# Row maxima of the second attention taken straight from PSUM, with the exponentials reading the bank

## The chip, the cores and the metric

The kernel runs on one core of a Trainium2 chip, in float32. The metric is the device time of one launch in microseconds, the median of several runs. The engines are named as the profile names them: PE (TensorE, matrix products and transposes), DVE (VectorE), ACT (ScalarE), POOL (GpSimd), SP (the queue that issues the DMAs).

## The reference, cut to what matters

32 sequences of 256 rows of 512 (`x`), each with a context of 256 rows of 256. Two cross attentions in a row; the second is the one that the change touches:

```python
def _L0_xattn_ref(emb, latent, ...):          # softmax over the query axis, then LayerNorm
    w = softmax(einsum('bte,bme->btm', emb @ Wq + bq, latent @ Wk + bk) * scale, axis=1)
    x = einsum('btm,bme->bte', w, latent @ Wv + bv) + emb
    return (x - mean(x)) * rsqrt(var(x) + EPS) * gamma + beta

def _L1_xattn_ref(query, key, ...):           # softmax over the key axis
    Q, K, V = query @ Wq + bq, key @ Wk + bk, key @ Wv + bv
    weights = softmax(einsum('bqh,bkh->bqk', Q, K) * scale, axis=-1)
    return query + einsum('bqk,bkh->bqh', weights, V) @ Wo + bo
```

The kernel folds the projections: the scores are `n Wqk c^T` with one product matrix `Wqk`, and what the biases add is a term per column (taken into `y1`) and a term per row, `r1` plus a constant `s`. A term that is the same along a whole row of scores cancels in the second softmax, as `exp(a + t - (m + t)) = exp(a - m)`.

## The kernel before, in words

The 32 sequences are handled in 16 pairs. A pair has J = 4 blocks of 128 rows (two per sequence); a sequence's scores are 256 x 256 and fill one PSUM bank as 128 partitions x 512 (RT = 2 blocks of 128 rows, side by side). Every product is made of three passes in the fp32r type (high by high, high by low, low by high), so each tile that comes out of PE is read twice: ACT rounds it to its high part, DVE subtracts to get the low part (`low`, L795, whose row is L801 or L803).

The work is software pipelined by hand. `run` (L283) calls `iteration` 17 times per engine: number 0 by itself, 14 in a hardware loop of seven turns, then number 15 (`before_last`) and number 16 (`last`). One iteration does the first attention and the norm of its own pair (`it.front`) and the second attention of the pair before (`it.back`). Each of the five engines has its own instruction list in a fixed order; they meet through semaphores only. Each PSUM bank has a pair, `filled[b]` (PE is done) and `emptied[b]` (the readers are done); `BANK` gives the bank of each tile. The tiles `s1` (scores of the second attention, one bank for each of the sequences b = 0 and b = 1) lie in banks 2 and 3, which next take `pr` 3 and `pc` 1.

The order around the change, in an iteration with both halves:

- PE: `scores1` (L516) fills `s1` 0 and `s1` 1; then the output products `pr` 0 and `pr` 1 of the first attention; then `transpose_probs` (L556) for b = 0 and b = 1, which needs the exponentials, four transposes each into bank `pt`; then `pr` 2, `pc` 0, `pr` 3, `pc` 1 (`pc` needs both parts of `pt`) and the products `out` 0 to 3 (`out` 0 and 1 need `pc_lo` 0, `out` 2 and 3 need `pc_lo` 1). The next iteration begins with transposes of its inputs.
- DVE: the low part of `wc` 1, then `maxima1` (L942), then `norm_and_output` (L983): `add` 0, `statistics` 0, `add` 1, low parts of `pt` 0 and 1, `statistics` 1, the reciprocal of the row sums (`rinv1`, L1029), `add` 2, `aggregate` 0 (which gives `var_eps`, L1003), `statistics` 2, low part of `pc` 0, `normalise` 0 and 1 (L1007), `add` 3, `statistics` 3, low part of `pc` 1.
- ACT: four `bias_of_rows` (L710), then `softmax1` (L698): for each b two exponentials of 128 x 256 with their row sums; then the high parts of `pt`, and `sum_x_products` (L726) and the high parts of `pc` in turn.
- POOL: four `add_bias` (L1198), two `add_beta` (L1214), `x_products` 0 and 1 (L1170), `rstds` (L1177, waits for `var_eps`), `x_products` 2 and 3. All read and write SBUF.

`maxima1` before: `r1s = r1 + s` once; then per b two instructions that read half a bank, add `r1s`, write the result to `E1` in SBUF and take its maximum as they go, and one small instruction that negates the two maxima (`neg1`). ACT then turns `E1` into exponentials in place, with `neg1` as bias. The bank is given back by DVE, and the exponentials are announced by `exp1_ready`.

Of the kernel before, what the change touches and what calls it, by code (L numbers as in the profile page):

```python
# [29 lines left out]
ALU = mybir.AluOpType  # L30
ACT = mybir.ActivationFunctionType
AX_X = mybir.AxisListType.X
P = 128
BANKS = 8
LOWEST = -3.4028235e38
# [35 lines left out]
BANK = place_banks()  # L71
# [57 lines left out]
def two_cross_attentions(nc, x, ctx, wq0, bq0, wk0, bk0, wv0, bv0, gamma, beta,  # L129
                         wq1, bq1, wk1, bk1, wv1, bv1, wo1, bo1, out):  # L130
    S, T, D = x.shape
    M, C = ctx.shape[1:]
    PAIRS = S // 2
    KD, KC = D // P, C // P
    J = 2 * T // P
    RT, RM = T // P, M // P
# [7 lines left out]
    with ExitStack() as whole:  # L144
        def sb(name, shape, dt=F32, scope=whole):
            return scope.enter_context(nc.sbuf_tensor(name, shape, dt))
# [4 lines left out]
        def sem(name):  # L151
            return whole.enter_context(nc.semaphore(name))
# [11 lines left out]
        ccol = [t[:, KD:KD + KC + 1] for t in terms]  # L164
# [21 lines left out]
        bias = [prod[0][:], prod[1][:], bias2[:], RB[:]]  # L186
        x_prod = [E0[:, n].rearrange("p m t -> p (m t)") for n in range(2)]
        mx0, neg0, sum0, rinv0 = (sb(n, [P, J]) for n in ("mx0", "neg0", "sum0", "rinv0"))
        r1, r1s, top1, neg1, sum1, rinv1 = (sb(n, [P, J]) for n in ("r1", "r1s", "top1", "neg1", "sum1", "rinv1"))
        stats = sb("stats", [P, J, 6])  # L190
        mv = sb("mv", [P, J, 2])
        var_eps = sb("var_eps", [P, J])
# [17 lines left out]
        with ExitStack() as stage1:  # L210
# [18 lines left out]
        E1 = sb("e1", [P, 2, RT, M])  # L229
# [3 lines left out]
        emptied = [sem(f"emptied{b}") for b in range(BANKS)]  # L233
# [19 lines left out]
        var_ready, rstd_ready, n_ready = sem("var_ready"), sem("rstd_ready"), sem("n_ready")  # L253
        prod_ready, r1_ready = sem("prod_ready"), sem("r1_ready")
        x_prod_ready = sem("x_prod_ready")
        r1s_ready, top1_ready, neg1_ready, exp1_ready, rinv1_ready = (sem("r1s_ready"), sem("top1_ready"),
                                                                      sem("neg1_ready"), sem("exp1_ready"),
                                                                      sem("rinv1_ready"))
        scaled_ready, resid_ready = sem("scaled_ready"), sem("resid_ready")

        block = whole.enter_context(nc.Block())
# [1 line left out]
        def at(tile):  # L263
            return psum[BANK[tile]]

        def wait_filled(eng, it, name, k=0):
            eng.wait_ge(filled[BANK[name, k]], it.fill((name, k)))

        def wait_emptied(eng, it, name, k=0):
            eng.wait_ge(emptied[BANK[name, k]], it.fill((name, k)))  # L270
# [96 lines left out]
        def _(pe):  # L367
# [186 lines left out]
                    "rs")  # L554

            def transpose_probs(it, b):  # L556
                pe.wait_ge(exp1_ready, it.times(2, b - 1))
                transposes(it, "pt", b, [E1[:, b, tt, mt * P:(mt + 1) * P] for mt in range(RM) for tt in range(RT)])

            def apply(it, name, j, source, left, right):  # L560
# [64 lines left out]
        def _(act):  # L625
# [72 lines left out]
            def softmax1(it):  # L698
                for b in range(2):
                    act.wait_ge(neg1_ready, it.times(2, b - 1))  # L700
                    for tt in range(RT):
                        q = b * RT + tt
                        e = act.activation(E1[:, b, tt, :], E1[:, b, tt, :], ACT.Exp,
                                           bias=neg1[:, q:q + 1], accum_out=sum1[:, q:q + 1])
                    e.then_inc(exp1_ready, 1)

            def bias_of_rows(it, j):

# [20 lines left out]
            def iteration(it):  # L729
# [40 lines left out]
                if it.back:  # L770
                    softmax1(it)
# [20 lines left out]
        def _(dve):  # L792
# [149 lines left out]
            def maxima1(it):  # L942


                dve.wait_ge(r1_ready, it.times(J, 0))
                dve.tensor_scalar(r1s[:], r1[:], ccol[1][:, KC:KC + 1], None, ALU.add).then_inc(r1s_ready, 1)
                for b in range(2):
                    wait_filled(dve, it, "s1", b)
                    if b == 0:
                        dve.wait_ge(r1s_ready, it.times(1, 0))  # L950
                    for tt in range(RT):
                        q = b * RT + tt
                        i = dve.tensor_scalar(E1[:, b, tt, :], at(("s1", b))[:, tt * M:(tt + 1) * M],
                                              r1s[:, q:q + 1], LOWEST, ALU.add, ALU.max, accum_out=top1[:, q:q + 1])
                        i.then_inc(*((emptied[BANK["s1", b]], 1) if tt == RT - 1 else (top1_ready, 1)))

                    dve.wait_ge(top1_ready, it.times(2, b - 1))
                    wait_emptied(dve, it, "s1", b)
                    q = slice(b * RT, (b + 1) * RT)
                    dve.tensor_scalar(neg1[:, q], top1[:, q], -1.0, None, ALU.mult).then_inc(neg1_ready, 1)  # L960

            def normalise0(it):
                for b in range(2):
# [19 lines left out]
            def norm_and_output(it):  # L983


                xn = XN[it.parity]

                def add(j):
                    wait_filled(dve, it, "pr", j)
                    dve.wait_ge(x_biased, it.times(J, j + 1))  # L990
                    dve.tensor_tensor(xn[:, j, :], at(("pr", j))[:], xn[:, j, :], ALU.add)\  # L991
                       .then_inc(emptied[BANK["pr", j]], 1)

                def statistics(j):
                    wait_emptied(dve, it, "pr", j)
                    dve.bn_stats(stats[:, j, :], xn[:, j, :]).then_inc(stats_ready, 1)  # L996

                def aggregate(b):
                    for j in range(b * RT, (b + 1) * RT):
                        dve.bn_aggr(mv[:, j, :], stats[:, j, :]).then_inc(mv_ready, 1)  # L1000
                    dve.wait_ge(mv_ready, it.times(J, (b + 1) * RT))
                    q = slice(b * RT, (b + 1) * RT)
                    dve.tensor_scalar(var_eps[:, q], mv[:, q, 1], EPS, None, ALU.add).then_inc(var_ready, 1)  # L1003

                def normalise(j):
                    dve.wait_ge(rstd_ready, it.times(2, j // RT + 1))
                    dve.tensor_scalar(N[:, j, :], xn[:, j, :], mv[:, j, 0:1], rstd[:, j:j + 1], ALU.subtract,  # L1007
                                      ALU.mult).then_inc(n_ready, 1)

                def cut_pc(b):  # L1010
                    low(it, "pc", b, halves(PC[1], b), halves(PC[0], b), per=2, back=1)

                def cut_pt(b):
                    low(it, "pt", b, halves(PT[1], b), halves(PT[0], b), per=2, back=1)

                if it.front:
                    add(0)
                    statistics(0)
                    add(1)
                if it.back:  # L1020
                    cut_pt(0)
                    cut_pt(1)
                if it.front:
                    statistics(1)
                if it.back:
                    dve.wait_ge(exp1_ready, it.times(2, 0))
                    if it.last:
                        wait_emptied(dve, it, "late", 3)
                    dve.reciprocal(rinv1[:], sum1[:]).then_inc(rinv1_ready, 1)  # L1029
                if it.front:  # L1030
                    dve.wait_ge(stats_ready, it.times(J, RT))
                    add(2)
                    aggregate(0)
                    statistics(2)
                if it.back:
                    cut_pc(0)
                if it.front:

                    if it.back:
                        wait_filled(dve, it, "nT", KD - 1)  # L1040
                        dve.wait_ge(scaled_ready, it.times(J, 0))
                    normalise(0)
                    normalise(1)
                    add(3)
                    statistics(3)
                if it.before_last:

                    dve.wait_ge(stats_ready, it.times(J, J))
                    aggregate(1)
                if it.back:  # L1050
                    cut_pc(1)
                if it.before_last:
                    normalise(2)
                    normalise(3)
                if it.back:
                    dve.wait_ge(rinv1_ready, it.times(1, 0))
                    output(it, 0)
                    if it.front and not it.before_last:
                        dve.wait_ge(stats_ready, it.times(J, J))
                    output(it, 1)  # L1060
                if it.front and not it.before_last:
                    if not it.back:
                        dve.wait_ge(stats_ready, it.times(J, J))
                    aggregate(1)
                    if not it.back:
                        finish_beta(it)
                if it.back and not it.before_last:
                    output(it, 2)
                if it.front and not it.before_last:
                    normalise(2)  # L1070
                    normalise(3)
                if it.back and not it.before_last:
                    output(it, 3)
# [205 lines left out]
```

## Time and profile before

| what | value |
|---|---|
| median of 3 runs | 721.17 us (719.84 to 721.45) |
| profiled execution, its own time | 719.84 us |
| its span, first to last instruction | 717.8 us, 12706 instructions |
| PE busy | 687.4 us, 96% of the span |
| DVE busy | 597.1 us, 83% |
| POOL busy | 489.5 us, 68% |
| ACT busy | 426.6 us, 59% |

Shares are of the span. The profiled execution's own time is 2.0 us above its span; this part lies ahead of the first instruction and behind the last. The profile's chain of waits, followed back from the last instruction, gives PE 74%, DVE 19%, POOL 3%, ACT 1% of the span.

### The profile page before, as it was taken

Reading aid. Unit: us, or ns where it says so; the run is one execution under the profiler, and the core shown is the slowest. Engines: PE = TensorE matmul, PEld = TensorE weight load, DVE = VectorE, ACT = ScalarE, POOL = GpSimd, SP = SyncE. Lnnn points to the kernel's source line nnn. Section 1 sums busy time; section 2 is a strip of 40 time slices with the busy share of each in tenths; the row PEclk is TensorE's granted clock in tenths of the full one; section 3 lists DMA queues with packets and bytes.
Section 4 is the critical chain, followed back from the end, with each engine's and each line's share of the span. In section 5 each row is a group of like instructions: output and inputs, shape, how many; then the busy total and the mean of one; then the engine's idle time right before and its main releaser. Section 6 shows DMA issues by size and latency. Waiting matters only on the chain.

```text
span 717.8 us, 12706 instructions
## 1 busy us (share of the span) xinstructions
PE 687.4 (96%) x4107; PEld 596.5 (83%) x4107; DVE 597.1 (83%) x1362; ACT 426.6 (59%) x1009; POOL 489.5 (68%) x391
## 2 busy tenths in 40 slices
PE   8997999999999999999999999999999999999987
PEld 6875978988797898879788887978888798888876
DVE  4898698897979789797978879797887979798865
ACT  2644747657484765748476574847557484756632
POOL 0177776948486795848678584858868485886753
PEclk9998999999999999999999999999999999999999
DMA  8802004040210404021040403004040300301003
GB/s 287 299 1 64 25 1 147 2 146 0 79 67 0 146 0 146 0 95 51 0 146 0 146 0 114 32 7 139 0 146 0 126 21 25 121 0 59 1 0 118
DMA packets 30336, 49.50 MB, mean 69 GB/s; under 512 B 2160, under 2 KB 10352, under 8 KB 30320
## 3 DMA queue, kind: packets, MB, share of 16 engines
q1 hardware_dynamic: 30320, 49.29, 20.5%
q8 instruction: 9, 0.15, 0.1%
q14 instruction: 7, 0.06, 0.0%
HBM read 32.51 MB, written 16.78 MB: 69 GB/s over the span
## 4 chain that ended last, share of the span: by engine, by line
PE 74%; DVE 19%; issue 3%; POOL 3%; DMA 1%; ACT 1%; SPq 0%; DVEq 0%; POOLq 0%
PE bank L385 61%; PE bank L392 12%; DVE n L1007 6%; DVE stats L996 3%; DVE pc_lo L803 2%; DVE var_eps L1003 2%; DVE x_odd L991 1%; DVE x_even L991 1%; PE bank L405 1%; POOL x_even L1198 1%; DMA wk_sb<-in_L_xattn_Wk_dram 1%; DVE rb L918 1%; DVE n L827 1%; POOL wq_sb L1158 1%; POOL wq_sb L1154 1%
## 5 line engine op out<-in xcount | busy, mean ns | idle before, releaser
L1185 POOL TENSOR_TENSOR prod<-n,u_b 128x512 f32<-128x512 f32 x64 | 81.6, 1296 | 5.9 <-ACT prod L716 5.9
L801 DVE SCALAR_TENSOR_TENSOR y_lo<-bank,terms,y_hi 128x512 fp32r<-128x512 f32 x64 | 45.6, 749 | 37.1 <-ACT y_hi L630 37.1
L1214 POOL TENSOR_TENSOR r<-r,beta_b 128x512 f32<-128x512 f32 x60 | 76.3, 1300 | 0.0
L1207 POOL TENSOR_TENSOR r<-n,gamma_b 128x512 f32<-128x512 f32 x60 | 75.6, 1288 | 0.0
L632 ACT ACTIVATE xT_hi<-bank 128x512 fp32r<-128x512 f32 x64 | 33.0, 605 | 70.5 <-PE bank L392 70.5
L630 ACT ACTIVATE y_hi<-bank,terms 128x512 fp32r<-128x512 f32 x64 | 42.0, 679 | 52.0 <-PE bank L385 51.9
L385 PE MATMUL bank<-wvo_hi,pc_hi 128*128 128x512 f32 x128 | 52.2, 408 | 15.8 <-DVE pc_lo L803 15.8
L1177 POOL TENSOR_TENSOR rstd<-var_eps,minus_half 128x2 f32<-128x2 f32 x32 | 22.3, 697 | 62.1 <-DVE var_eps L1003 60.5
L726 ACT ACTIVATE e<-e 128x512 f32<-128x512 f32 x60 | 37.8, 630 | 35.6 <-POOL e L1170 35.0
L1146 POOL TENSOR_TENSOR cn_even_lo<-ctxn,cn_even_hi 128x1024 fp32r<-128x1024 f32 x8 | 19.2, 2395 | 56.6 <-ACT cn_even_hi L740 56.6
L385 PE MATMUL bank<-xT_hi,wqk_hi 128*128 128x512 f32 x128 | 52.8, 412 | 1.1 <-DVE xT_lo L803 1.1
L385 PE MATMUL bank<-wv_hi,wc_hi 128*128 128x512 f32 x128 | 52.0, 407 | 0.6 <-issue 0.6
L385 PE MATMUL bank<-xT_lo,wqk_hi 128*128 128x512 f32 x128 | 51.4, 402 | 0.0
L385 PE MATMUL bank<-xT_hi,wqk_lo 128*128 128x512 f32 x128 | 51.2, 400 | 0.0
L385 PE MATMUL bank<-wvo_lo,pc_hi 128*128 128x512 f32 x128 | 50.5, 395 | 0.0
L385 PE MATMUL bank<-wvo_hi,pc_lo 128*128 128x512 f32 x128 | 50.5, 395 | 0.0
L385 PE MATMUL bank<-wv_lo,wc_hi 128*128 128x512 f32 x128 | 50.5, 395 | 0.0
L385 PE MATMUL bank<-wv_hi,wc_lo 128*128 128x512 f32 x128 | 50.5, 395 | 0.0
L385 PE MATMUL bank<-nT_hi,wqk_lo 128*128 128x512 f32 x128 | 50.3, 393 | 0.0
L385 PE MATMUL bank<-nT_hi,wqk_hi 128*128 128x512 f32 x128 | 50.2, 392 | 0.0
L385 PE MATMUL bank<-nT_lo,wqk_hi 128*128 128x512 f32 x128 | 49.9, 390 | 0.0
L1190 POOL TENSOR_TENSOR y_lo<-w_lo 128x512 fp32r<-128x512 f32 x16 | 21.1, 1317 | 39.6 <-DVE w_lo L971 39.6
(198 smaller groups left out, 2475.6 us busy)
## 6 DMA issues: line engine op xcount, KB each, us to landing
out_dram<-r SPq DMA_DIRECT2D x15, 1024.0 KB, 5.0
x_even<-in_x_dram SPq DMA_DIRECT2D x8, 1024.0 KB, 7.5
ctxn<-in_ctx_dram SPq DMA_DIRECT2D x16, 512.0 KB, 4.0
x_odd<-in_x_dram SPq DMA_DIRECT2D x8, 1024.0 KB, 7.0
wq_sb<-in_L_xattn_Wq_dram SPq DMA_DIRECT2D x4, 256.0 KB, 3.7
wk_sb<-in_L_xattn_Wk_dram SPq DMA_DIRECT2D x2, 512.0 KB, 7.3
wv_sb<-in_L_xattn_Wv_dram SPq DMA_DIRECT2D x2, 512.0 KB, 9.4
wq_sb<-in_L_xattn_Wq_dram SPq DMA_DIRECT2D x1, 1024.0 KB, 11.3
```

What stands on the lines that cost most here:

```text
L385: mm = pe.matmul(dst, w, m, start=first and n == 0, stop=last and n == len(terms) - 1)
L392: mm = pe.transpose(dst[:, n * P:(n + 1) * P], src, ident[:])
L630: i = act.activation(dst, at((name, k))[:], ACT.Identity, bias=bias)
L632: i = act.activation(dst, at((name, k))[:], ACT.Copy)
L726: act.activation(x_prod[j % 2], x_prod[j % 2], ACT.Copy, accum_out=r0[:, j:j + 1]).then_inc(r0_ready, 1)
L801: i = dve.scalar_tensor_tensor(dst, src, bias, high.bitcast(F32), ALU.add, ALU.subtract)
L996: dve.bn_stats(stats[:, j, :], xn[:, j, :]).then_inc(stats_ready, 1)
L1007: dve.tensor_scalar(N[:, j, :], xn[:, j, :], mv[:, j, 0:1], rstd[:, j:j + 1], ALU.subtract, ALU.mult).then_inc(n_ready, 1)
L1177: pool.tensor_tensor(rstd[:, q], var_eps[:, q], minus_half[:, q], ALU.pow).then_inc(rstd_ready, 1)
L1185: pool.tensor_tensor(prod[j % 2][:], N[:, j, :], u_b[1][:], ALU.mult).then_inc(prod_ready, 1)
L1207: pool.tensor_tensor(r[:, j, :], N[:, j, :], gamma_b[:], ALU.mult).then_inc(scaled_ready, 1)
L1214: pool.tensor_tensor(r[:, j, :], r[:, j, :], beta_b[:], ALU.add).then_inc(resid_ready, 1)
```

## The change

`r1s` and `exp1_ready` go. `maxima1` now takes the maxima of a whole bank with one `tensor_reduce` per b, straight from PSUM and without the row term, and then makes the bias of the exponentials with two small `scalar_tensor_tensor` per b: `top1 = (r1 + s) + mx1`, and `neg1 = (r1 + s) - top1`. `softmax1` reads the scores from the PSUM bank instead of `E1`, and gives the bank back itself. Whoever waited for `exp1_ready` (PE ahead of the transposes, DVE ahead of `rinv1`) now waits for the bank to be given back.

```diff
-                pe.wait_ge(exp1_ready, it.times(2, b - 1))
+                wait_emptied(pe, it, "s1", b)
...
-                        e = act.activation(E1[:, b, tt, :], E1[:, b, tt, :], ACT.Exp,
+                        e = act.activation(E1[:, b, tt, :], at(("s1", b))[:, tt * M:(tt + 1) * M], ACT.Exp,
                                            bias=neg1[:, q:q + 1], accum_out=sum1[:, q:q + 1])
-                    e.then_inc(exp1_ready, 1)
+                    e.then_inc(emptied[BANK["s1", b]], 1)
...
             def maxima1(it):
+                s = ccol[1][:, KC:KC + 1]
                 dve.wait_ge(r1_ready, it.times(J, 0))
-                dve.tensor_scalar(r1s[:], r1[:], ccol[1][:, KC:KC + 1], None, ALU.add).then_inc(r1s_ready, 1)
                 for b in range(2):
                     wait_filled(dve, it, "s1", b)
-                    if b == 0:
-                        dve.wait_ge(r1s_ready, it.times(1, 0))
-                    for tt in range(RT):
-                        q = b * RT + tt
-                        i = dve.tensor_scalar(E1[:, b, tt, :], at(("s1", b))[:, tt * M:(tt + 1) * M],
-                                              r1s[:, q:q + 1], LOWEST, ALU.add, ALU.max, accum_out=top1[:, q:q + 1])
-                        i.then_inc(*((emptied[BANK["s1", b]], 1) if tt == RT - 1 else (top1_ready, 1)))
-
+                    q = slice(b * RT, (b + 1) * RT)
+                    dve.tensor_reduce(mx1[:, q], at(("s1", b))[:].rearrange("p (t m) -> p t m", t=RT), AX_X,
+                                      ALU.max).then_inc(mx1_ready, 1)
+                    dve.wait_ge(mx1_ready, it.times(2, b - 1))
+                    dve.scalar_tensor_tensor(top1[:, q], r1[:, q], s, mx1[:, q], ALU.add, ALU.add)\
+                       .then_inc(top1_ready, 1)
                     dve.wait_ge(top1_ready, it.times(2, b - 1))
-                    wait_emptied(dve, it, "s1", b)
-                    q = slice(b * RT, (b + 1) * RT)
-                    dve.tensor_scalar(neg1[:, q], top1[:, q], -1.0, None, ALU.mult).then_inc(neg1_ready, 1)
+                    dve.scalar_tensor_tensor(neg1[:, q], r1[:, q], s, top1[:, q], ALU.add, ALU.subtract)\
+                       .then_inc(neg1_ready, 1)
...
-                    dve.wait_ge(exp1_ready, it.times(2, 0))
+                    wait_emptied(dve, it, "s1", 1)
```

## Rows read from the trace of the kernel before

**Rows 1.** Cores: span, and mean clock granted to PE.
```profile
core 0: 717.8 us, clock 0.993
```
**Rows 2.** Windows, loop's middle: length, busy of PE, PEld, DVE, ACT, POOL, clock, DMA.
```profile
340.00:380.00 40.00, 38.84 (x236) 33.87 (x235) 34.45 (x79) 24.30 (x60) 28.70 (x24) 1.00 0.20 66
```
**Rows 3.** Waits, whole span: total us, times, longest.
```profile
PE bank L385 <- DVE pc_lo L803: 15.8, 14, 1.2
```
**Rows 4.** Timeline of DVE in `maxima1`: start, us, engine, line, operation [idle before].
```profile
297.72 0.28 DVE L946 TENSOR_SCALAR r1s<-r,terms 128x4 f32<-128x4 f32 x1
298.03 0.48 DVE L953 TENSOR_SCALAR_CACHE_REDUCE e<-bank,r1s 128x256 f32<-128x256 f32 x1
...
300.22 0.27 DVE L960 TENSOR_SCALAR neg<-top 128x2 f32<-128x2 f32 x1
300.62 0.69 DVE L991 TENSOR_TENSOR x_even<-bank,x_even 128x512 f32<-128x512 f32 x1
```
**Rows 5.** Timeline of ACT: the exponentials of b = 1.
```profile
300.53 0.51 ACT L703 ACTIVATE e<-e,neg 128x256 f32<-128x256 f32 x1
...
301.44 0.19 ACT L703 ACTIVATION_READ_ACCUMULATOR e<-e,neg 128x1 f32 x1
```
**Rows 6.** Timeline of PE: transposes of the exponentials; `out` 2.
```profile
301.83 1.03 PE L392 MATMUL bank<-ident,e 128*128 128x128 f32 x8
...
312.45 0.50 PE L385 MATMUL bank<-wvo_hi,pc_hi 128*128 128x512 f32 x1 [1.11 <-DVE pc_lo L803]
```
**Rows 7.** Timeline of POOL from `add_bias` to the last `x_products`.
```profile
296.67 2.55 POOL L1198 TENSOR_TENSOR x_even<-prod,x_even 128x512 f32<-128x512 f32 x2 [0.48 <-ACT prod L710]
...
300.42 1.30 POOL L1198 TENSOR_TENSOR x_even<-rb,x_even 128x512 f32<-128x512 f32 x1
301.67 1.30 POOL L1214 TENSOR_TENSOR r<-r,beta_b 128x512 f32<-128x512 f32 x1
...
304.15 2.56 POOL L1170 TENSOR_TENSOR e<-x_odd,u_b 128x512 f32<-128x512 f32 x2
...
307.47 2.72 POOL L1170 TENSOR_TENSOR e<-x_odd,u_b 128x512 f32<-128x512 f32 x2
```
**Rows 8.** Line L971: duration in ns, min/median/max.
```profile
L971 DVE SCALAR_TENSOR_TENSOR w_lo<-e,rinv,w_hi x64: 468/474/1225, 37.0 to 666.3; 128x256 fp32r<-128x256 f32 x64
```
**Rows 9.** Timelines of POOL and DVE: one L971 and what ran beside it.
```profile
331.14 1.31 POOL L1185 TENSOR_TENSOR prod<-n,u_b 128x512 f32<-128x512 f32 x1
...
331.52 1.21 DVE L971 SCALAR_TENSOR_TENSOR w_lo<-e,rinv,w_hi 128x256 fp32r<-128x256 f32 x1 [0.24 <-ACT w_hi L695]
```
**Rows 10.** Timeline of DVE from the low parts of `pt` on.
```profile
303.10 1.29 DVE L803 TENSOR_TENSOR pt_lo<-bank,pt_hi 128x512 fp32r<-128x512 f32 x2 [0.38 <-ACT pt_hi L632]
...
305.90 0.83 DVE L1003 TENSOR_SCALAR var_eps<-mv 128x2 f32<-128x2 f32 x1
...
307.83 1.21 DVE L1007 TENSOR_SCALAR n<-x_even,mv,rstd 128x512 f32<-128x512 f32 x1
...
308.96 1.51 DVE L1007 TENSOR_SCALAR n<-x_even,mv,rstd 128x512 f32<-128x512 f32 x1
```
**Rows 11.** Timelines of DVE, POOL and PE in the last iteration.
```profile
699.35 1.33 DVE L946 TENSOR_SCALAR r1s<-r,terms 128x4 f32<-128x4 f32 x1
700.62 5.00 POOL L1214 TENSOR_TENSOR x_even<-x_even,beta_b 128x512 f32<-128x512 f32 x4
703.02 0.17 DVE L960 TENSOR_SCALAR neg<-top 128x2 f32<-128x2 f32 x1
705.57 0.39 PE L385 MATMUL bank<-pt_hi,cn_odd_hi 128*128 128x256 f32 x1 [0.55 <-DVE pt_lo L803]
```
**Rows 12.** Timeline of PE: the longest idle time after the first pair.
```profile
688.22 3.53 PE L392 MATMUL bank<-ident,n 128*128 128x128 f32 x16 [2.38 <-DVE n L1007]
```
**Rows 13.** Windows around it: granted clock is the third number from the end.
```profile
684.00:688.00 4.00, 1.83 (x8) 1.12 (x6) 3.73 (x6) 0.00 (x0) 3.32 (x3) 1.00 0.00 0
688.00:692.00 4.00, 3.79 (x18) 3.74 (x19) 3.16 (x6) 2.01 (x4) 0.00 (x0) 0.57 0.00 0
```

More of the change, by code:

```diff
@@ L188, in two_cross_attentions @@
         mx0, neg0, sum0, rinv0 = (sb(n, [P, J]) for n in ("mx0", "neg0", "sum0", "rinv0"))
-        r1, r1s, top1, neg1, sum1, rinv1 = (sb(n, [P, J]) for n in ("r1", "r1s", "top1", "neg1", "sum1", "rinv1"))
+        r1, mx1, top1, neg1, sum1, rinv1 = (sb(n, [P, J]) for n in ("r1", "mx1", "top1", "neg1", "sum1", "rinv1"))
         stats = sb("stats", [P, J, 6])
@@ L255, in two_cross_attentions @@
         x_prod_ready = sem("x_prod_ready")
-        r1s_ready, top1_ready, neg1_ready, exp1_ready, rinv1_ready = (sem("r1s_ready"), sem("top1_ready"),
-                                                                      sem("neg1_ready"), sem("exp1_ready"),
-                                                                      sem("rinv1_ready"))
+        mx1_ready, top1_ready, neg1_ready, rinv1_ready = (sem("mx1_ready"), sem("top1_ready"),
+                                                          sem("neg1_ready"), sem("rinv1_ready"))
         scaled_ready, resid_ready = sem("scaled_ready"), sem("resid_ready")
```

## The prediction, made before the changed kernel was run

> **What bounds the kernel now.** I read the cores first (one core, 717.8 us, clock 0.993 [rows 1]), then the windows of the loop: in 40 us PE is busy 38.84 us, DVE 34.45 us [rows 2]. PE sets the pace, and only PE's idle time can be won or added to. The waits name that idle time: 14 stalls of PE on the low part of `pc` 1, 15.8 us together, 1.1 us in each of the 14 loop iterations [rows 3]. The timelines of one iteration then show what makes that wait late and what stands around `maxima1`. It is DVE: from 303.10, when it takes the low parts of `pt` after a wait of 0.38 us for ACT, it works without a break until `out` 2 starts on PE at 312.45 [rows 6, 10]. The two `normalise` in it take 1.21 and 1.51 us.
>
> `maxima1` and the exponentials are hidden now. `neg1` of b = 1 is ready at 300.49 [rows 4], its exponentials end at 301.63 [rows 5], and PE, busy with `pr` 1, begins the eight transposes at 301.83 and gets to the four of b = 1 at about 302.2 (half of 1.03 us less the overlap) [rows 6]. So there is 0.6 us of slack on PE's side and 0.4 us on DVE's.
>
> **What is removed, and what that is worth.** DVE loses `r1s` (0.28), four reductions of 128x256 and two small `tensor_scalar` (0.27 us the second) [rows 4]. Two `tensor_reduce` over 128x512 take the place of the four at 0.48 us. No such instruction is in the trace. The nearest row, `add` 0 with 128x512 from PSUM, took 0.69 us; two of L953 took 0.96 us [rows 4]. I take 0.69; from 0.5 to 0.96 us it ends ahead of the boundary of POOL that the next instruction waits for (below), so both ends give the same sum. The exponentials read PSUM instead of SBUF; I keep 0.51 us each, 1.10 us for the pair [rows 5], within 0.1 us either way. The bank is given back by ACT at the end of the exponentials instead of by DVE. Its next users, `pr` 3 and `pc` 1, come behind the transposes on PE's list, which need the same exponentials, so this costs nothing. All of this by itself is worth nothing in the loop, because it is hidden.
>
> **What is added: four small instructions that stop for POOL.** This decides. DVE's `w_lo` at L971 reads two tensors in SBUF. Of its 64 instances most take 474 ns, but the slowest took 1225 [rows 8]. The slow one is the first of its four in an iteration, 331.52 to 332.73; POOL's product ran from 331.14 to 332.45 [rows 9], so DVE finished 0.28 us after POOL's end, as if it had only started there. Size doesn't matter: `r1s`, 128x4, took 1.33 us in the last iteration, 699.35 to 700.68, and POOL changed instructions at 700.62 [rows 11]. And two in a row each pay: `normalise` 0 began at 307.83 and ended at 309.04, POOL's boundary being about 308.75 (half way from 307.47 to 310.19); `normalise` 1 was queued at 308.96, POOL's next instruction had got in first, and it ended at 310.47, 0.28 us after POOL did at 310.19 [rows 7, 10]. What reads PSUM and at most one SBUF tensor isn't held: L953 took 0.48 us and `add` 0.69 us with POOL at work [rows 4, 7]. The new `scalar_tensor_tensor` read `r1` and `mx1`, then `r1` and `top1`: two SBUF tensors each, and the second must wait for the first.
>
> The Trainium skill, SBUF — State Buffer, section "Who interferes with whom", says that a DVE instruction with two SBUF inputs contends with a GpSimd instruction that reads SBUF, that the one issued first holds the shared ports for its whole length, and that on trn2 `tensor_reduce` never contends. The rows agree on the first two; no run here shows the third yet. By its opposite, the sum would be that of the fourth rival below.
>
> **Placing them in the loop.** POOL works without a break from 296.67 to 306.71, with boundaries at about 297.93, 299.22, 300.47, 301.72, 302.96 and 304.21 [rows 7]. With b = 0: `tensor_reduce` from 297.72 to 298.4, first small instruction held to 299.22, second to 300.5. With b = 1: `tensor_reduce` to 301.2, first small one held to 301.75, second to 303.0 (POOL itself slips some hundredths each time). `neg1` of b = 1 is ready at about 303.07 instead of 300.49: 2.58 us late.
>
> - PE: exponentials of b = 1 end 1.10 + 0.05 us later, at 304.2, where PE wanted them at 302.2: a new stall of 2.0 us ahead of the second group of transposes. Those of b = 0 end at 301.7, just in time for 301.83.
> - DVE: `add` 0 starts 2.6 us late; the 0.38 us wait at `pt_lo` absorbs part, so the chain runs 2.2 us late. `var_eps` took 0.83 us because POOL held it [rows 10]; now POOL is done with its first two `x_products` and waits itself, so it takes 0.17, as the small one in the last iteration [rows 11]: 1.54 us late. `rstd` (0.70) and the third `x_products` follow on POOL; the latter runs from about 309.0 to 310.3, `normalise` 0 ends 0.28 us behind it, `normalise` 1 another 1.4 us on: 1.5 us late, and so is `pc_lo` 1.
>
> So `out` 2 starts 1.5 us later than 312.45. Of the 2.0 us stall, 0.5 us is taken back from the 1.1 us gap. Fourteen loop iterations: 21.0 us.
>
> **The ends.** Iteration 15 has no `x_products`, so `var_eps` gains nothing and the whole 2.2 us stays. In the last iteration nothing hides the path: POOL's `add_beta` runs from 700.62 in 1.25 us steps, boundaries 701.9, 703.15, 704.4, 705.65; the small ones of b = 0 end at 701.9 and 703.2, those of b = 1 at 704.45 and 705.7, against 703.19 before [rows 11]. The high part of `pt` 0 stands behind the exponentials of b = 1 on ACT, so PE's first product moves from 705.57 by the same 2.5 us; I take 2.6 with the DVE instruction between.
>
> **PE's clock.** After an idle time of 2.38 us the granted clock fell to half (1.2 GHz) [rows 12, 13]: the 4 us from 688.0 had a mean of 0.57, so 0.43 x 4 = 1.7 us of work lost. Idle times of 1.1 us never did that. The new one of 2.0 us is between, nearer to the first. In the loop a fall costs less than 1.7 us, as PE still has about 0.7 us from start to start ahead of `out` 2: 1.0 us. Bounds are no falls (0) and one in each iteration (14 us). I take 4 us, about one in four stalls, because the new idle time is a fifth shorter than the one that did it. In the last iteration three stalls stand close together, 4 of 5 us; I take 1.5 us, between 0 and 1.7.
>
> **Sum.** 719.84 (the profiled execution's own time) + 21.0 + 2.2 + 2.6 + 4.0 + 1.5 = 751.1 us. The median of the runs shown is 721.17, 1.3 us above the profiled one, within their spread; I leave it out. Prediction 751 us, 4.2% slower. The small unknowns (length of `tensor_reduce`, PSUM reads of ACT) only shift events between boundaries; if `neg1` of b = 1 moved 0.3 us either way, that is 14 x 0.3 = 4 us.
>
> **Rivals.**
> 1. The lock as above but no falls of the clock in the loop: 751.1 - 4.0 - 1.5 = 745.6 us; with one in each: 761 us. Both are in my case's own range, 744 to 762.
> 2. The second small instruction isn't held, since POOL's next has not reached its reads 40 ns after the first one ends. Then `neg1` of b = 0 is ready at 299.4 and of b = 1, held to the boundary at 300.47, at 300.6, 0.1 us late: within the slack. The loop gives about 0 to 0.2 us an iteration, the ends 1 us: 720 to 724 us. For it: such small instructions may need the port briefly. Against it: `normalise` 1 lost its turn [rows 10]. If it is held only sometimes, 3 boundaries of 4, PE stalls 0.7 us: near 728.
> 3. No contention at all, or the small instructions fit in anywhere; this is the one that ends at not slower. Place: `maxima1`; price: `neg1` of b = 1 ready after 0.69 + 2 x 0.2 us, as before; in the last iteration `r1s` with its 1.33 us is gone and 0.3 us is won: 719.6 to 721 us. It decides from the point where `neg1` of b = 1 is ready before 301.1, that is with PE's slack intact. Against it stands L971 in each iteration where POOL was at work.
> 4. `tensor_reduce` is held too: two more boundaries, `neg1` 5 us late, PE stalls 4.4 us, net 3.9 in each iteration: 719.84 + 14 x 3.9 + 10 = 784 us. Against it: it has one input, in PSUM, like L953.
>
> **Chances.** My case 0.80, rival 2 0.10 (most of it above 721.3), rival 3 0.05, rival 4 0.04; 0.01 for a real gain. Range 741 to 762: my case, with the falls of the clock as its width and 3 us below it for a stall shorter than worked out; rivals 2 to 4 are left out. Within 0.2% (1.4 us) is about what a measurement of this kernel can't tell from no change. Faster 0.02, same 0.06, slower 0.92.
>
> **What would show it.** Right: the four new `scalar_tensor_tensor` of 128x2 in each iteration at 0.8 to 1.3 us, each ending just behind an instruction of POOL; a wait of PE on ACT's exponentials of 2.0 us, some 15 times; the wait on `pc_lo` 1 down from 1.1 to some 0.6 us; `var_eps` at 0.17 us. Wrong: small instructions at 0.1 to 0.2 us while POOL runs (rival 3), only every second one long (rival 2), `tensor_reduce` above 1 us (rival 4). The row of granted clock shows how many falls there are; more or fewer than about four in the loop makes the clock's term wrong by 1 us each.

## The result, and the profile after

The changed kernel takes 739.08 us (median of 4 runs, 738.49 to 739.46) against 721.31 us (719.84 to 721.58, 4 runs): the ratio is 1.025, with a 95% interval of 1.0232 to 1.0268. It is 17.8 us slower. I had forecast 751 us, from 741 to 762: the sign and the place were right, the size was 12 us too large, and the time lies below the range.

The profiled execution after took 739.57 us, with a span of 737.5 us. The page, and one window in the middle of the loop (its columns as in [rows 2]):
```profile
span 737.5 us, 12580 instructions
PE 690.4 (94%) x4107; PEld 596.5 (81%) x4107; DVE 623.4 (85%) x1282; ACT 422.5 (57%) x1009; POOL 489.0 (66%) x391
...
340.00:380.00 40.00, 38.05 (x237) 33.32 (x236) 35.09 (x73) 23.08 (x56) 29.21 (x24) 1.00 0.20 66
```
PE has as many instructions as before, and is busy 0.8 us less in 40 us [rows 2]. DVE has 80 instructions fewer and is busy 26 us longer in all: the change made its work shorter and its waiting longer, and a wait inside an instruction is counted as busy.

The two small instructions by line (min/median/max in ns), and the waits that answer to [rows 3]:
```profile
L952 DVE SCALAR_TENSOR_TENSOR top<-r,terms,mx x32: 584/615/806, 90.0 to 719.9; 128x2 f32<-128x2 f32 x32
...
L955 DVE SCALAR_TENSOR_TENSOR neg<-r,terms,top x32: 1185/1198/1217, 90.7 to 720.5; 128x2 f32<-128x2 f32 x32
```
```profile
ACT e L702 <- DVE neg L955: 52.7, 32, 5.3
...
PE bank L391 <- ACT e L702: 27.6, 17, 1.8
...
PE bank L384 <- DVE pc_lo L802: 4.2, 14, 0.3
```
The second of the two always lasts 1.2 us, whatever the iteration. PE now stalls 1.6 us on the exponentials, 17 times, and its gap on `pc_lo` 1 is 0.3 us instead of 1.1.

One iteration of the loop on DVE, then POOL, then PE:
```profile
302.39 0.69 DVE L949 TENSOR_REDUCE mx<-bank 128x2 f32<-128x512 f32 x1
303.12 0.68 DVE L952 SCALAR_TENSOR_TENSOR top<-r,terms,mx 128x2 f32<-128x2 f32 x1
303.83 1.21 DVE L955 SCALAR_TENSOR_TENSOR neg<-r,terms,top 128x2 f32<-128x2 f32 x1
304.96 0.68 DVE L949 TENSOR_REDUCE mx<-bank 128x2 f32<-128x512 f32 x1
305.68 0.61 DVE L952 SCALAR_TENSOR_TENSOR top<-r,terms,mx 128x2 f32<-128x2 f32 x1
306.33 1.19 DVE L955 SCALAR_TENSOR_TENSOR neg<-r,terms,top 128x2 f32<-128x2 f32 x1
307.44 0.68 DVE L987 TENSOR_TENSOR x_even<-bank,x_even 128x512 f32<-128x512 f32 x1
```
```profile
301.22 2.56 POOL L1194 TENSOR_TENSOR x_even<-prod,x_even 128x512 f32<-128x512 f32 x2 [0.46 <-ACT prod L709]
303.73 1.30 POOL L1194 TENSOR_TENSOR x_even<-bias,x_even 128x512 f32<-128x512 f32 x1
304.97 1.30 POOL L1194 TENSOR_TENSOR x_even<-rb,x_even 128x512 f32<-128x512 f32 x1
306.22 2.50 POOL L1210 TENSOR_TENSOR r<-r,beta_b 128x512 f32<-128x512 f32 x2
```
```profile
308.62 0.66 PE L391 MATMUL bank<-ident,e 128*128 128x128 f32 x4 [1.65 <-ACT e L702]
...
318.05 0.50 PE L384 MATMUL bank<-wvo_hi,pc_hi 128*128 128x512 f32 x1 [0.30 <-DVE pc_lo L802]
```
Lay the DVE rows beside POOL's. The small instructions end at 303.80, 305.04, 306.29 and 307.52; POOL's instructions end at about 303.78, 305.03, 306.27 and 307.50. Each ends some 0.02 us behind one of POOL's. The four boundaries of the forecast are there. The reductions from PSUM, with POOL at work beside them, keep 0.68 us.

### The profile page after: what moved, and what is told of

It reads as the page before. It is cut to its first block, busy times and chain, and to the rows that moved or that the text cites. A ratio compares the mean times of both kernels' runs of the same rounds, so it can differ in the third digit from the quotient of the medians.

```text
span 737.5 us, 12580 instructions
## 1 busy us (share of the span) xinstructions
PE 690.4 (94%) x4107; PEld 596.5 (81%) x4107; DVE 623.4 (85%) x1282; ACT 422.5 (57%) x1009; POOL 489.0 (66%) x391
## 4 chain that ended last, share of the span: by engine, by line
PE 55%; DVE 32%; ACT 5%; issue 4%; POOL 2%; DMA 1%; DVEq 0%; SPq 0%; POOLq 0%
PE bank L384 43%; PE bank L391 11%; DVE n L1003 6%; DVE neg L955 5%; DVE mx L949 3%; DVE top L952 3%; DVE stats L992 3%; DVE pc_lo L802 2%; DVE e L1109 2%; ACT e L702 2%; DVE wc_lo L802 1%; DVE x_odd L987 1%; DVE x_even L987 1%; ACT prod L709 1%; ACT wc_hi L631 1%
## 5 line engine op out<-in xcount | busy, mean ns | idle before, releaser
L702 ACT ACTIVATE e<-bank,neg 128x256 f32<-128x256 f32 x64 | 29.7, 469 | 52.7 <-DVE neg L955 52.7
L631 ACT ACTIVATE pc_hi<-bank 128x512 fp32r<-128x512 f32 x32 | 19.2, 599 | 51.2 <-PE bank L384 51.2
```

The lines of the kernel that those rows point to most:

```text
L631: i = act.activation(dst, at((name, k))[:], ACT.Copy)
L702: e = act.activation(E1[:, b, tt, :], at(("s1", b))[:, tt * M:(tt + 1) * M], ACT.Exp, bias=neg1[:, q:q + 1], accum_out=sum1[:, q:q + 1])
```

## The experiments

**Without the small instructions.** The reduction writes the negated maximum:
```diff
-                    dve.tensor_reduce(mx1[:, q], at(("s1", b))[:].rearrange("p (t m) -> p t m", t=RT), AX_X,
-                                      ALU.max).then_inc(mx1_ready, 1)
-                    dve.wait_ge(mx1_ready, it.times(2, b - 1))
-                    dve.scalar_tensor_tensor(top1[:, q], r1[:, q], s, mx1[:, q], ALU.add, ALU.add)\
-                       .then_inc(top1_ready, 1)
-                    dve.wait_ge(top1_ready, it.times(2, b - 1))
-                    dve.scalar_tensor_tensor(neg1[:, q], r1[:, q], s, top1[:, q], ALU.add, ALU.subtract)\
-                       .then_inc(neg1_ready, 1)
+                    dve.tensor_reduce(neg1[:, q], at(("s1", b))[:].rearrange("p (t m) -> p t m", t=RT), AX_X,
+                                      ALU.max, negate=True).then_inc(neg1_ready, 1)
```


> The changed kernel without its four small instructions: tensor_reduce writes the negated maximum itself, so neg1 is ready as soon as the reduction ends; exponentials still read PSUM and give the bank back. Theory (the held small instructions are the whole cost): neg1 of b = 1 ready about 0.5 us earlier than in the kernel before, PE without a stall on the exponentials, the wait on pc_lo 1 back at 1.1 us in each of 14 iterations; 719 to 720.5 us, at most 1 us below the kernel before from the end. Rival (the cost is in reading the maxima and exponentials straight from PSUM and giving the bank back late): the stall stays, 735 us or more.

Measured: 720.17 us against 721.45, ratio 0.9976 (0.9961 to 0.999), profiled span 715.8 us. The waits of its trace:
```profile
PE bank L384 <- DVE pc_lo L802: 16.0, 14, 1.2
```
The 17.8 us are gone, though the exponentials still read PSUM and ACT still gives the bank back. The small instructions are the whole cost. The loop is as before (gap 16.0 us in 14, 41.61 us an iteration in both). Whether the 0.2% below the kernel before belong to the change is open: of the 2.0 us between the two profiled spans, 0.55 us arose ahead of the loop, and some 1.1 to 1.5 us are PE's clock, which fell behind the long idle time ahead of the last iteration before [rows 12, 13] and kept its level here, with the same idle time:
```profile
687.66 1.97 PE L391 MATMUL bank<-ident,n 128*128 128x128 f32 x16 [2.39 <-DVE n L997]
...
688.00:692.00 4.00, 3.81 (x25) 3.22 (x24) 3.41 (x6) 3.28 (x8) 0.84 (x1) 1.00 0.00 0
```

**One small instruction instead of two.**
```diff
+                    dve.tensor_scalar(neg1[:, q], mx1[:, q], -1.0, None, ALU.mult).then_inc(neg1_ready, 1)
```
in place of both.

> The changed kernel with one small instruction per b instead of two: neg1 = mx1 times -1, a tensor_scalar of 128x2 from SBUF, as before the change. Theory (each held instruction costs one instruction of POOL): neg1 of b = 1 ready at the boundary of POOL as in the kernel before, two boundaries earlier than in the changed one; 719.5 to 722 us. Rival (the second held instruction costs nothing, the first all): near 739 us.

Measured: 721.27 us, ratio 0.9994 (0.9973 to 1.0014): no change. So the price doesn't start with the first held instruction. Its row shows why: it is held too, with 0.64 us in the median, but `neg1` then still comes within the slack that [rows 5, 6] showed:
```profile
L952 DVE TENSOR_SCALAR neg<-mx x32: 536/644/1193, 92.6 to 705.7; 128x2 f32<-128x2 f32 x32
```

**POOL writes without reading.** `add_bias` and `add_beta` became a 128x2 product and a memset of the other 510 columns, so this kernel leaves out the input rows and the bias in the one and the whole residual in the other, and its output is not that of the reference.

> The changed kernel, where add_bias and add_beta on POOL are each a product of 128x2 and a memset of the rest instead of a sum of 128x512: the bias of the rows and the residual are left out. POOL then hardly reads SBUF beside maxima1. Theory (held by POOL's reads of SBUF): the small instructions of maxima1 take 0.1 to 0.2 us in place of 0.6 and 1.2, PE's stall on the exponentials is gone; 715 to 722 us. If a POOL instruction that only writes holds them as well, they take up to the length of a memset. Rival (a two-input instruction behind another waits for something in DVE itself): they stay at 0.6 and 1.2 us, near 739 us.

Measured: 711.12 us (one run, with profile). DVE, then POOL beside it:
```profile
336.49 0.22 DVE L952 SCALAR_TENSOR_TENSOR top<-r,terms,mx 128x2 f32<-128x2 f32 x1
336.74 0.22 DVE L955 SCALAR_TENSOR_TENSOR neg<-r,terms,top 128x2 f32<-128x2 f32 x1
```
```profile
336.29 0.19 POOL L1194 TENSOR_TENSOR x_odd<-minus_half 128x2 f32<-128x2 f32 x1
336.42 0.52 POOL L1195 MEMSET x_odd<- 128x510 f32 x1
```
The same two instructions take 0.22 us each (all 64 of them 0.220 to 0.223) while a memset of 0.52 us runs on POOL. Two of them behind one another cost 0.47 us by themselves; the remaining 1.4 us of a pair is POOL's. That rules out a cause within DVE, and an instruction of POOL that only writes doesn't hold them. The Trainium skill, SBUF — State Buffer, section "Who interferes with whom", says two things that bear on this: a DVE instruction with two SBUF inputs contends with POOL's reads and not with its writes, and `tensor_reduce` doesn't contend on trn2. The traces agree, with 0.22 us here and 0.68 us for the reduction above. (The time below 720 us is from the shorter work on POOL: `var_eps` isn't held, 0.17 us against 0.83 before [rows 10], and PE's gap on `pc_lo` 1 is 0.5 us instead of 1.1.)

**A third small instruction, in b = 1 alone.**
```diff
+                    if b == 1:
+                        dve.scalar_tensor_tensor(mid1[:, q], top1[:, q], 1.0, top1[:, q], ALU.mult, ALU.max)\
+                           .then_inc(mid1_ready, 1)
+                        dve.wait_ge(mid1_ready, it.times(1, 0))
+                        top = mid1
+                    dve.scalar_tensor_tensor(neg1[:, q], r1[:, q], s, top[:, q], ALU.add, ALU.subtract)\
```


> The changed kernel with a third small scalar_tensor_tensor with two SBUF inputs (times 1, maximum with itself) between the two of b = 1 alone. Theory: it is held for one more instruction of POOL, 1.25 us; PE's stall on the exponentials goes from 1.65 to 2.9 us and pc_lo 1 comes 1.2 us later: 739 + 14 x 1.2 + 2 x 1.25 = 758.5 us if PE's clock keeps its level; if it falls to 1.2 GHz at an idle time of 2.9 us, as it did at 2.2 and 2.4 us ahead of the last iteration, 1.0 to 1.7 us more for each fall, up to 780 us. Rival (small instructions cost only their own 0.1 us): 740 to 742 us.

Measured: 815.02 us, far above both. The third one itself was held as expected (1.19 us), but an old instruction that the change doesn't touch, `neg0` of b = 0 in the first softmax (L940, 128x2), had gone from 0.2 to 4.07 us in 14 iterations. ACT waited for it:
```profile
ACT e L688 <- DVE neg L940: 65.8, 18, 4.4
```
The same thing came up in the next run, and I first had to find out about that.

**The change in iterations 15 and 16 alone**, the loop as before:
```diff
-                    maxima1(it)
+                    (maxima1_late if late(it) else maxima1)(it)
```
and the same choice in `softmax1` and the two waits.

> The kernel before with the changed maxima1, softmax1 and waits in iterations 15 and 16 alone, the loop as before. Theory: the ends' share of the change, seen as 5.3 us between the two spans (14 loop iterations at 1.03 us make 14.4 of 19.7): 721.3 + 5.3 = 726.6 us, with PE's clock falling once more in the last iteration. Rival (the ends cost nothing, all is in the loop, or the last iteration's clock doesn't fall here): 721.5 to 725 us.

Measured: 767.18 us. This run can't tell the ends' share, as its loop wasn't that of the kernel before, although its instructions were. DVE and POOL in its loop:
```profile
343.07 4.08 DVE L951 TENSOR_SCALAR neg<-mx 128x2 f32<-128x2 f32 x1
```
```profile
339.53 5.11 POOL L1235 TENSOR_TENSOR r<-n,gamma_b 128x512 f32<-128x512 f32 x4
344.59 2.53 POOL L1213 TENSOR_TENSOR prod<-n,u_b 128x512 f32<-128x512 f32 x2
```
and in the kernel before:
```profile
328.46 0.23 DVE L940 TENSOR_SCALAR neg<-mx 128x2 f32<-128x2 f32 x1
```
```profile
324.90 5.03 POOL L1207 TENSOR_TENSOR r<-n,gamma_b 128x512 f32<-128x512 f32 x4
```
`neg0` asked (its row begins) 3.54 us after the first of the four products began in this run, and 3.56 us after it in the kernel before. There it got its turn at the next boundary. Here POOL's products were some hundredths of a us longer, so that more of one was left; POOL went on through that boundary and two more, and `neg0` ended only with POOL's last instruction of the row, at 347.15.

**Both again, with `neg0` made by ACT**, and the kernel before with it as control (the two waits ahead of it move along):
```diff
+                    act.activation(neg0[:, q], mx0[:, q], ACT.Copy, scale=-1.0).then_inc(neg0_ready, 1)
...
-                    dve.tensor_scalar(neg0[:, q], mx0[:, q], -1.0, None, ALU.mult).then_inc(neg0_ready, 1)
```


> The kernel with the change in iterations 15 and 16 alone, and with neg0 of the first softmax (a 128x2 negation) made by ACT instead of DVE. In the run of the same kernel with neg0 on DVE, neg0 of b = 0 took 4.08 us in each loop iteration, held over three boundaries of POOL, against 0.23 us in the kernel before. Theory: that hold alone was the 41 us which the ends can't explain; with it gone the loop is as before and the ends cost 5.3 us less the 0.2 us an iteration or so that the moved neg0 costs or gains: 722 to 730 us. Rival (something else in the loop got slower): 755 us or more.

> The changed kernel with the third small instruction of b = 1, and neg0 of the first softmax made by ACT. With neg0 on DVE it took 815 us, and neg0 of b = 0 was held 4.07 us in each iteration. Theory: without that hold what is left is one more instruction of POOL in b = 1, PE idle for 2.9 to 3.0 us ahead of the second transposes, pc_lo 1 1.2 us later, and PE's clock down to 1.2 GHz after most of these idle times: 760 to 780 us. Rival (the third instruction by itself has a larger price): above 790 us.

> The kernel before with neg0 made by ACT, as the control of the other two. Both theories: neg0 is hidden in both places, within 2 us of 721.5 us.

Measured: control 719.98 us, ratio 0.9986 (0.997 to 1.0002); late iterations alone 725.91 us (five runs, 724.26 to 729.30); third instruction 774.86 us. Against the control the ends cost 5.9 us, to within the 2 us or so by which these runs differ, and the hold of `neg0` made 41 and 40 us of the two runs above. One more small instruction in b = 1 costs 35.8 us over the changed kernel, far more than its 0.22 us of work. Part of it is the longer stall, 2.86 us instead of 1.65, and part is PE's clock:
```profile
322.18 0.66 PE L392 MATMUL bank<-ident,e 128*128 128x128 f32 x4 [2.86 <-ACT e L707]
...
501.63 0.66 PE L392 MATMUL bank<-ident,e 128*128 128x128 f32 x4 [2.88 <-ACT e L707]
```
```profile
core 0: 772.9 us, clock 0.956
...
318.00:322.00 4.00, 1.31 (x8) 0.88 (x6) 3.88 (x5) 1.34 (x6) 4.00 (x4) 1.00 0.00 0
322.00:326.00 4.00, 3.82 (x16) 3.35 (x17) 3.71 (x9) 1.82 (x6) 1.53 (x2) 0.64 0.00 0
```
Idle times of some 2.9 us did bring the clock down to 1.2 GHz, in 13 of the 14 loop iterations; the run before with the third instruction, with idle times of 3.03 us, had it in only 11 of 14. The stall at 501.63 is the one without a fall: from it to the next, at 545.57, it is 43.94 us, 1.3 us more than an iteration of the changed kernel (42.63), and the others take 44.7 to 46.1 us. In the changed kernel the clock kept its level in all 14, with idle times of 1.65 us.

**POOL out of the way of `normalise`.** The trace of before shows two `normalise` with 1.21 and 1.51 us for 0.5 us of work each [rows 10], which is PE's gap. One wait lets them go first:
```diff
+                    if j == 2:
+                        pool.wait_ge(n_ready, it.times(J, 2))
```
in `x_products`, put into the kernel before, the changed one, and the one with the negated reduction.

> The kernel before, with POOL waiting for the first two normalise ahead of its third x_products, and nothing else. Theory: as for the other kernel with this wait, PE's gap of 1.1 us ahead of out 2 goes: 703 to 707 us. Rival: no gain, as the chain on DVE is bound elsewhere, 720 us.

> The changed kernel with the same wait on POOL. Theory: the iteration of the changed kernel is longer by PE's stall on the exponentials (1.85 us from start to start) less the gap that it takes back; with the chain on DVE shortened by 1.6 us the rest of the gap (0.5 us from start to start, 0.3 as the profile counts it) goes too and the stall stays whole: 739 - 14 x 0.5 = 732 us, PE waiting 1.65 us for the exponentials as before. Rival (the late chain on DVE is what costs in the changed kernel, not PE's stall): near 717 us, as the chain gets 1.6 us back in each iteration.

> The kernel with the negated reduction and no small instructions, and POOL in addition waits for the first two normalise of the iteration ahead of its third x_products. Theory: in the kernel before, the two normalise took 2.64 us for 1.0 us of work because POOL's x_products held them; with POOL out of the way the chain to pc_lo 1 is 1.6 us shorter, more than PE's gap of 1.1 us, so the gap goes: 720 - 14 x 1.1 to 1.28 = 702 to 705 us, from the kernel with the negated reduction. Rival (x_products moved later hold something else, or their sums come too late for the next iteration's r0s): 712 us or more.

Measured: before with it 700.35 us, ratio 0.9708 (0.9693 to 0.9723); changed kernel with it 730.6 us; negated reduction with it 699.39 us, ratio 0.970 (0.9684 to 0.9716), the best of all. DVE and the window of this last kernel:
```profile
300.85 0.99 DVE L997 TENSOR_SCALAR n<-x_even,mv,rstd 128x512 f32<-128x512 f32 x2
...
340.00:380.00 40.00, 40.00 (x248) 35.39 (x247) 32.68 (x72) 25.66 (x62) 30.04 (x24) 1.00 0.20 66
```
PE has no idle time left in the loop. I had reckoned with 702 to 707 us; the loop gained 1.4 us an iteration (41.61 to 40.23 us in the kernel before, to 40.22 in this one) in place of 1.1 to 1.28, and the rest of the 21.2 us lies at the ends. In the changed kernel the wait brings 8.5 us only, since PE's stall on the exponentials stays whole:
```profile
PE bank L391 <- ACT e L702: 27.2, 17, 1.8
```
So in the changed kernel it is PE's stall that costs, and the late chain on DVE adds little. With the wait in both, the change costs 30.3 us (730.6 against 700.35) and an iteration takes 42.07 us instead of 40.23: the 1.84 us between them are the whole stall. In the kernels without it the gap of 1.1 us had paid for part of that.

## Why the prediction was right or wrong

The hold, its place and PE's stall were forecast rightly; two terms of the sum failed. The loop's 1.5 us an iteration (21.0 us) took too little of the delay on DVE as absorbed; it measured 1.0 us, 13.8 us for the loop, because 0.6 us of the delay was absorbed ahead of `pt_lo` instead of 0.4, and `add` 0 was only 2.27 us late instead of 2.6. And the 4.0 us for falls of the clock in the loop measured 0.

- *Four small instructions, each held to a boundary of POOL*: right, in all 16 `maxima1`. Shown by taking them away, by taking POOL's reads away, and by one more.
- *`neg1` of b = 1 2.58 us late*: 2.48. Counted from the first `add_bias` (301.22 against 296.67, so 4.55 us is to be taken off), it ends at 302.97 instead of 300.49.
- *PE's stall of 2.0 us*: 1.85 from start to start (308.62, where 306.77 would have followed the first group), 1.65 as the profile counts it. `neg1` was 0.1 us less late and the exponentials took 0.47 us from PSUM instead of 0.51 [rows 5].
- *The loop, 1.5 us an iteration*: this is the term that was mis-sized. `out` 2 comes 1.05 us late (318.05 - 4.55 = 313.50 against 312.45 [rows 6]). From one `out` 2 to the next it is 42.63 us instead of 41.61. The timeline of DVE shows where the difference arose; I had passed on 2.2 us to `pt_lo` after 2.6 us at `add` 0:
```profile
309.35 1.29 DVE L802 TENSOR_TENSOR pt_lo<-bank,pt_hi 128x512 fp32r<-128x512 f32 x2
...
312.15 0.17 DVE L999 TENSOR_SCALAR var_eps<-mv 128x2 f32<-128x2 f32 x1
313.42 2.66 DVE L1003 TENSOR_SCALAR n<-x_even,mv,rstd 128x512 f32<-128x512 f32 x2
```
  `add` 0 was 2.27 us late, not 2.6, since in the kernel before it had itself started 0.13 us behind `neg1`, waiting for its bank [rows 4], and now follows without a pause. Between it and `pt_lo` 0.57 us was absorbed (309.35 - 4.55 = 304.80 against 303.10 [rows 10]), where I had taken the 0.38 us that the profile calls idle; that number leaves out the overlap of neighbouring instructions, about 0.1 us. From there on all went as forecast: `var_eps` took 0.17 us instead of 0.83, and the two `normalise` 2.66 us as before. For the whole loop that is 13.8 us instead of 21.0: the last `out` 2 of the loop starts at 659.12 instead of 645.31.
- *Falls of the clock in the loop, 4 us*: wrong, there were none. I had put the idle time at 2.0 us and taken it to be nearer to the 2.38 us that brought a fall [rows 12]. It was 1.65 us. But the step behind the term, which read the chance of a fall off the length of the idle time, isn't borne out either: the idle time of 2.2 to 2.4 us ahead of the last iteration brought a fall in 7 of the 13 profiled executions (before and after among them) and none in the other 6, with 2.39 us in three of these (the negated reduction, and two with the wait on POOL). In the last iteration of the changed kernel the clock fell behind a stall of 1.78 us, while the one with 1.80 us in the changed kernel with the wait on POOL brought none. What decides stays open. What a fall costs in the loop had been put at 1.0 us; the run with the third instruction bears that out, as most of its iterations with a fall take 0.8 to 1.0 us more than the one without (two of them, with more time at the low clock, 2.1 us).
- *The ends, 6.3 us with the clock*: 5.9 us by the run with the late iterations alone, and 5.9 us by the two traces (that they agree to a tenth is chance, given the spread of the run): PE's first product after the long idle time moved from 688.22 to 704.27, 2.2 us more than the loop explains, as forecast; the first `pc` product of the last iteration another 2.4 us (forecast 2.6); and 1.2 us (forecast 1.5) for a fall of the clock behind three stalls. That fall is partly luck: the changed kernel with the wait on POOL had none in its last iteration. The rows of after:
```profile
704.27 3.54 PE L391 MATMUL bank<-ident,n 128*128 128x128 f32 x16 [2.23 <-DVE n L1003]
...
724.05 0.39 PE L384 MATMUL bank<-pt_hi,cn_odd_hi 128*128 128x256 f32 x1 [0.56 <-DVE pt_lo L802]
...
724.60:728.00 3.40, 3.40 (x18) 3.40 (x17) 1.02 (x3) 0.60 (x1) 0.00 (x0) 0.50 0.48 177
```
- *The range*: 13.8 + 5.9 = 19.7 us between the spans, against 31.3 forecast. Rival 1, "no falls of the clock in the loop", took off the 1.5 us of the last iteration as well (745.6 us; without the loop's falls alone it is 747.1). The range's lower end stood only 4.6 us below that, though the 1.5 us an iteration was a difference of two chains, 0.3 us in either being 4 us.

## What to carry to other kernels

Before a small elementwise instruction on VectorE is added, see whether it reads two SBUF tensors (or is a `tensor_scalar` from SBUF), and what GpSimd does beside it: its price is not its size but what is left of a GpSimd instruction, and one that depends on it pays a whole further one (0.6 and 1.2 us here). Where the same value can come out of an instruction that reads PSUM (here a flag on the reduction), or from ScalarE, take that. And long VectorE instructions in the profile that are short elsewhere are worth a try with a wait on GpSimd's side: here one wait gave 3%.

## What the runs showed of the hardware

- Held once isn't the worst case. `neg0` of b = 0 asked with 0.24 to 0.31 us of POOL's instruction left, and was held through that boundary and two more, 4.03 to 4.09 us, in iterations 2 to 15 of the two slow runs. In the same iterations of the kernel before, the changed one and the one with the negated reduction, where it asked with 0.15 to 0.23 us left, it got that boundary. Others that asked earlier, such as `neg0` of either b in iteration 1 (0.43 to 0.51 us left) or `r0s` (2.2 us left), got theirs, and `neg0` of b = 1 in iteration 15 of the changed kernel, which asked with 0.09 us left, missed one (1.38 us; PE had no stall by it). So the time left alone doesn't decide; what does stays open. A tenth of a us in when it asked moved the kernel by 40 us here.
- A `scalar_tensor_tensor` of 128x2 takes 0.22 us if nothing holds it, and one that waits for it can start 0.03 to 0.04 us later.
- The exponential of 128x256 took 0.470 us from PSUM and 0.502 us from SBUF.
